# Decoder layer: query and key projection of a later element moved from the cross-attention stretch into the FFN stretch, calls rearranged

## The diff under test

Nothing is computed otherwise; calls change places in the order of every engine. In a step, the projection and rotation of element n at the start of cross attention are gone. Instead element m (two ahead of a) is normalised, transposed, projected and rotated in the stretch between cross attention and FFN, and `output_a(a)` moves from behind the first `project_down` to a place ahead of all scores. `shifted` and `weigh` of element a move some places up, the scores of element n some places down. On VectorE the maxima of n start behind the second rotation and the norm of a. The rotated pieces are stored to DRAM one step earlier. The prologue is rearranged as well. Semaphore waits follow the new order.

```diff
@@ sync step
             def step(a, b, n, m):
-                if N:
-                    store_rotated(n)
-                if A:
-                    residual_input(a)
                 if M:
                     load_x(m)
+                if A:
+                    residual_input(a)
...
+                if M:
+                    store_rotated(m)
                 if N:
                     shifts(n, 0)
                     shifts(n, 1)
@@ tensor waits
             def transpose_a(a):
-                if a == 2:
-                    pe.wait_ge(att_ok, 1)
-                elif a > 2:
-                    pe.wait_ge(s_max, H * a)
-                    pe.wait_ge(mT_ok, 2 * a - 1)
+                if a > 1:
+                    pe.wait_ge(att_ok, a - 1)
             def project(a, w):
-                    if a > 2:
-                        pe.wait_ge(mT_ok, 2 * a)
             def scores(a, g, rotated):
-                    if a == 1:
-                        pe.wait_ge(x1_ok, 1)
-                    else:
-                        pe.wait_ge(att_lo, a)
+                    pe.wait_ge(x1_ok, a)
             def output_a(a):
-                elif a < NB - 1:
-                    pe.wait_ge(s_max, H * (a + 2))
@@ tensor step (lines under `if A:`, `if N:`, `if M:`)
                 transpose_b(b, 0)
-                    project(n, 0)
+                    shifted(a, 0)
                 queries(b, 0)
-                    project(n, 1)
                 queries(b, 1)
                 queries(b, 2)
                 scores2(b, 0)
-                    shifted(a, 0)
+                    shifted(a, 1)
                 queries(b, 3)
+                    shifted(a, 2)
                 scores2(b, 1)
-                    shifted(a, 1)
+                    shifted(a, 3)
+                    weigh(a, 0)
                 transpose2(b, 0)
...
                 output2(b, 3)
-                    turn_back_a(a)
                     project_v(n)
-                    scores(n, 0, n + 1)
+                    transpose_a(m)
+                    turn_back_a(a)
+                    project(m, 0)
                 transpose_b(b, 1)
-                    scores(n, 1, n + 1)
-                    scores(n, 2, n + 1)
+                    output_a(a)
+                    project(m, 1)
                 narrow(b)
-                    scores(n, 3, n + 1)
+                    scores(n, 0, min(n + 2, NB))
                 hidden(b, 0)
-                    scores(n, 4, n + 1)
-                    transpose_max(n, 0)
+                    scores(n, 1, min(n + 2, NB))
+                    scores(n, 2, min(n + 2, NB))
                 hidden(b, 1)
-                    scores(n, 5, n + 1)
+                    scores(n, 3, min(n + 2, NB))
                 hidden(b, 2)
-                    scores(n, 6, n + 1)
                 hidden(b, 3)
-                    scores(n, 7, n + 1)
+                    scores(n, 4, min(n + 2, NB))
                 project_down(b, 0)
-                    output_a(a)
-                    transpose_max(n, 1)
-                    transpose_a(m)
+                    transpose_max(n, 0)
+                    scores(n, 5, min(n + 2, NB))
+                    scores(n, 6, min(n + 2, NB))
                 project_down(b, 1)
+                    scores(n, 7, min(n + 2, NB))
                 project_down(b, 2)
                 project_down(b, 3)
+                    transpose_max(n, 1)
@@ vector step (the same)
                 xbT_part(b, 0)
-                    rotary(n, 0)
                 queries(b, 0)
-                    rotary(n, 1)
                 mask_bias(b)
                 queries(b, 1)
+                    statistics_a(m)
...
                     attention(a)
                 residual_b(b)
                 statistics_b(b, 1)
+                    xaT_part(m)
+                norm_b(b, 1)
                     attention_lo(a)
-                norm_b(b, 1)
-                    maxima(n, 0)
-                    maxima(n, 1)
+                    rotary(m, 0)
                 xbT_part(b, 1)
-                    maxima(n, 2) ... maxima(n, 5)
+                    residual_a(a)
+                    statistics_b(a, 0)
+                    rotary(m, 1)
                 narrow_lo(b)
-                    maxima(n, 6) ... split_max(n, 1), hidden_lo(b, 0..2) between
-                    residual_a(a)
-                    statistics_b(a, 0)
-                    xaT_part(m)
-                hidden_lo(b, 3)
                     norm_b(a, 0)
+                    maxima(n, 0) ... split_max(n, 1), hidden_lo(b, 0..3) between
                     context_keys(a)
                 result(b)
```

More of the change, by code:

```diff
@@ L375, in first @@
                 weight(QKV_W)
+                weight(WK_W)
+                load_x(1)
+                trig_tables()
                 weight(CTX_W)
-                weight(WK_W)
-                trig_tables()
+                biases()
                 weight(PJ_W)
-                load_x(1)
+                weight(WO_W)
+                store_rotated(0)
                 weight(WV_W)
[L382 to L385, removed]
                 stacks(0, 0)
                 stacks(0, 1)
-                weight(WO_W)
                 residual_input(0)
+                load_x(2)
+                weight(WO2_W)
+                store_keys(0)
                 store_keys(1)
-                load_x(2)
                 store_keys(2)
+                weight(WQ_W)
                 store_keys(3)
@@ L591, in step @@
                     causal(a, 3)
+                normalise(b, 1)
+                if M:
+                    inverse_deviation(rs_a, lna_ve, lna_rs, m)
+                if A:
                     causal(a, 4)
@@ L981, in first @@
                 scores(0, 7, 2)
+                values2(0)
+                shifted(0, 0)
+                values2(1)
+                transpose_max(0, 1)
+                shifted(0, 1)
                 values2(2)
[L983 to L986, removed]
                 shifted(0, 2)
-                values2(3)
                 shifted(0, 3)
                 weigh(0, 0)
-                lora_down(1)
                 shifted(0, 4)
+                values2(3)
                 shifted(0, 5)
+                lora_down(0)
                 shifted(0, 6)
                 weigh(0, 1)
+                values2(4)
                 shifted(0, 7)
-                values2(4)
+                lora_down(1)
                 weigh(0, 2)
                 weigh(0, 3)
+                turn_a(0)
                 lora_down(2)
-                turn_a(0)
+                transpose_a(2)
+                turn_back_a(0)
                 project_v(1)
-                turn_back_a(0)
-                transpose_a(2)
+                lora_down(3)
                 output_a(0)
                 project(2, 0)
-                lora_down(3)
+                spread_largest(0)
                 transpose_b(0, 0)
@@ L1012, in first @@
                 scores(1, 0, 3)
+                scores(1, 1, 3)
                 scores2(0, 0)
                 queries(0, 2)
+                scores(1, 2, 3)
                 queries(0, 3)
-                scores(1, 1, 3)
                 scores2(0, 1)
+                scores(1, 3, 3)
                 transpose2(0, 0)
-                spread_largest(0)
-                scores(1, 2, 3)
-                scores(1, 3, 3)
                 weigh2(0, 0)
@@ L1026, in first @@
                 output2(0, 0)
+                weigh2(0, 1)
+                transpose_max(1, 0)
                 scores(1, 5, 3)
                 scores2(0, 3)
-                weigh2(0, 1)
-                transpose_max(1, 0)
-                scores(1, 6, 3)
                 transpose2(0, 2)
@@ L1034, in first @@
                 weigh2(0, 2)
+                scores(1, 6, 3)
                 scores(1, 7, 3)
@@ L1043, in first @@
                 shifted(1, 2)
+                transpose_b(0, 1)
                 shifted(1, 3)
@@ L1059, in first @@
                 project_v(2)
+                transpose_a(3)
                 turn_back_a(1)
                 hidden(0, 3)
[L1062 to L1065, removed]
+                project(3, 0)
+                output_a(1)
+                project(3, 1)
+                scores(2, 0, 4)
+                scores(2, 1, 4)
+                scores(2, 2, 4)
+                scores(2, 3, 4)
                 project_down(0, 0)
-                scores(2, 4, 3)
+                scores(2, 4, 4)
                 project_down(0, 1)
-                scores(2, 5, 3)
                 transpose_max(2, 0)
-                scores(2, 6, 3)
-                scores(2, 7, 3)
+                scores(2, 5, 4)
                 project_down(0, 2)
-                output_a(1)
+                scores(2, 6, 4)
+                scores(2, 7, 4)
+                project_down(0, 3)
                 transpose_max(2, 1)
-                transpose_a(3)
-                project_down(0, 3)
             def step(a, b, n, m):
@@ L1090, in step @@
                 if A:
```

(102 more changed lines are left out.)

252 lines of the change are left out of this document (113 added, 139 removed).

## What the kernel has to compute

```python
def attn(X, W_q, W_k, W_v, W_o):                 # 16 heads of 16, causal, rotary
    Qr, Kr = rope(X @ W_q.T), rope(X @ W_k.T)
    scores = einsum('bhqd,bhkd->bhqk', Qr, Kr) * 16 ** -0.5
    pattern = softmax(where(causal, neg, scores))
    return heads(pattern @ Vh) @ W_o.T

def xattn(Q, C, mask):                           # 16 heads of 64, 77 context rows
    ...
def ffn(h):                                      # 8-bit fake-quantised weights + LoRA of rank 16, 256 -> 1024 -> 256
    h = gelu(h @ Wq_fc.T + b_fc + 2 * (h @ A_fc.T) @ B_fc.T)
    return h @ Wq_pj.T + b_pj + 2 * (h @ A_pj.T) @ B_pj.T

x = x + attn(layernorm(x))
x = x + xattn(layernorm(x), ctx)
x = x + ffn(layernorm(x))
```

## Where the time went without the edit

| | |
|---|---|
| time, median of 3 | 664.13 us (659.54 to 668.09) |
| profiled execution | 658.99 us, span 657.2 us |
| TensorE busy | 547.2 us, 83% |
| VectorE busy | 406.4 us, 62% |
| ScalarE busy | 297.6 us, 45% |
| GpSimd busy | 193.8 us, 29% |
| granted TensorE clock, mean | 0.902 |
| longest waits of TensorE | scores for the maxima of VectorE 18.5 us; second transposes of the layer norm for its result 15.3 us; scores for their stack load 9.3 us |

### Profiler output for the unedited kernel

One profiled execution on the slowest core, in us unless ns is written; L12 is line 12 of the kernel. 1 busy time (PEld: TensorE's weight loads), 2 busy tenths in 40 slices (PEclk: granted clock), 3 DMA queues, 4 the chain that ended last, 5 costly groups with the idle time before them and its releaser, 6 DMA issues. The chain is left out here.

```text
span 657.2 us, 11993 instructions
## 1 busy us (share of the span) xinstructions
PE 547.2 (83%) x4526; PEld 463.2 (70%) x4526; DVE 406.4 (62%) x1121; ACT 297.6 (45%) x450; POOL 193.8 (29%) x284
## 2 busy tenths in 40 slices
PE   3958887869689979997999799979897989687846
PEld 3945576647577769776987688769776977487636
DVE  4557467963775588648864886478656755345432
ACT  3415422346227443654465346635563536353313
POOL 3514631343244303430253025401540114111210
PEclk9979788986799979997999699979998879988958
DMA  8691572214013300331034102320223000000000
GB/s 300 202 275 62 210 187 41 84 48 95 1 48 107 82 18 34 107 85 29 19 104 95 36 14 102 86 52 3 97 60 79 19 18 21 20 1 17 1 1 16
DMA packets 47162, 47.28 MB, mean 72 GB/s; under 512 B 14673, under 2 KB 42977, under 8 KB 47105
## 3 DMA queue, kind: packets, MB, share of 16 engines
q1 hardware_dynamic: 45600, 41.57, 22.5%
q0 software_dynamic: 1504, 4.95, 2.2%
HBM read 30.71 MB, written 15.53 MB: 70 GB/s over the span
## 5 line engine op out<-in xcount | busy, mean ns | idle before, releaser
L1636 DVE CUSTOM_DVE_ANT_0 banks<-banks,causal_qk 128x256 f32<-128x256 f32 (+1 forms) x256 | 84.0, 389 | 27.1 <-PE banks L750 26.9
L502 POOL TENSOR_TENSOR rs_b<-rs_b,half_a 128x2 f32<-128x2 f32 x16 | 12.9, 805 | 204.7 <-DVE rs_b L1580 204.7
L517 POOL TENSOR_SCALAR_AFFINE_SELECT probs<-probs 128x256 f32<-128x256 f32 x128 | 55.0, 456 | 61.4 <-ACT probs L1260 61.4
L1260 ACT ACTIVATE probs<-banks 128x768 f32<-128x768 f32 x64 | 51.8, 809 | 30.2 <-PE banks L774 29.4
L506 POOL TENSOR_TENSOR work<-work,rc 128x616 f32<-128x616 f32 x32 | 39.8, 1244 | 81.8 <-DVE rc L1725 81.8
L750 PE MATMUL banks<-k_stack,q_stack 48*128 48x256 f32 (+1 forms) x256 | 33.8, 347 | 33.5 <-DVE mneg L1636 18.5
L750 PEld LDWEIGHTS banks<-k_stack,q_stack 48*128 48x128 f32 x256 | 24.0, 227 | 46.0 <-DVE mneg L1636 18.5
L1592 DVE TENSOR_TENSOR c_lo<-banks,c_hi 128x512 fp32r<-128x512 f32 x32 | 22.1, 692 | 51.1 <-ACT c_hi L1228 50.2
L624 PE MATMUL banks<-k_hi,q_hi 128*128 128x256 f32 (+1 forms) x160 | 52.8, 330 | 0.3 <-ACT work L1214 0.3
L936 PE MATMUL banks<-xbT_hi,wfc_hi 128*128 128x256 f32 x128 | 45.7, 368 | 4.4 <-DVE up_x L1592 4.1
L624 PE MATMUL banks<-xbT_hi,wq_hi 128*128 128x256 f32 x128 | 40.0, 312 | 7.8 <-issue 7.8
(11 more groups left out here) (180 smaller groups left out, 1739.7 us busy)
## 6 DMA issues: line engine op xcount, KB each, us to landing
rot_dram<-rot_s_hi SPq DMA_DIRECT2D x16, 256.0 KB, 2.1
rot_dram<-rot_s_lo SPq DMA_DIRECT2D x16, 256.0 KB, 2.1
q_stack<-rot_dram SPq DMA_DIRECT2D x32, 128.0 KB, 2.7
k_stack<-rot_dram SPq DMA_DIRECT2D x32, 128.0 KB, 3.2
k_raw<-k_dram SPq DMA_DIRECT2D x16, 154.0 KB, 3.3
v<-v_dram SPq DMA_DIRECT2D x8, 308.0 KB
x_in<-in_x SPq DMA_DIRECT2D x8, 256.0 KB, 3.2
q_stack<-rot_dram SPq DMA_DIRECT2D x32, 64.0 KB, 2.9
```

Source lines behind the costliest of these rows:

```text
L517: last = pool.affine_select(out=diagonal, in_=diagonal, compare_op=ALU.is_ge, fill=0.0, base=0, pattern=[[0, 2], [1, P]], channel_multipli ...
L1260: act.activation(probs[:, n:n + 2, :], bank[:, 0:2, P:4 * P], ACT.Exp, scale=SCALE).then_inc(p_ok, 1)
L1636: last = dve.tensor_tensor_reduce(out=held[:, at], in0=held[:, at], in1=bias, scale=-1.0, scalar=HUGE, op0=ALU.add, op1=ALU.min, accum_out ...
```

## On the chip

Change in run time: -1.5%.

| | before | after |
|---|---|---|
| time, median | 662.5 us (659.54 to 668.09, 4 runs) | 651.81 us (649.7 to 654.34, 4 runs) |
| ratio | | 0.9847, 95% interval 0.9805 to 0.989 |
| profiled execution | 658.99 us, span 657.2 us | 654.34 us, span 652.6 us |
| mean granted clock there | 0.902 | 0.913 |

The kernel is 1.5% faster, 7 to 13 us by the interval. With a fourth execution the median before is 662.5 us, where three gave 664.13 us. The two profiled executions lie only 4.6 us apart; that of before is among its kernel's fastest and that of after is its kernel's slowest, so the two traces show less than half of the difference between the medians.

The account below looks back on a forecast made before the run. TensorE was taken to bound cross attention, VectorE the stretch between it and FFN; 3.5 us a step times six gives 21 us, prologue 0 give or take 8: 664 - 21 = 643, taken as 645 us, range 626 to 664.

Parts of the forecast that it names:

- 3.5 us a step, times six steps: Whole step: first half gains net 2.3 us, second half 1 to 2 us; sum 3.5 us, over six steps 21 us.
- the 2.3 us forecast: First half of a step: loses 3.3 us of projections, gets back about 1 us of exposed softmax latency, net 2.3 us.
- forecast 1 to 2 us shorter: Second half of a step: bound by VectorE, so it gains only 1 to 2 us.
- if the clock holds: Between cross attention and FFN: some 5 us of dense matmuls keep the clock up, doubling speed behind them, worth 3 to 4 us.
- VectorE as the bound: Second half of a step: 2.8 us rotation, residual and norm precede the maxima, which start some 8 us later; VectorE limits it.
- the strongest danger: Step start: late maxima delay shift rows and shifted scores, TensorE waits 2 to 3 us more, and the kernel ends at 670 us.

## Afterwards

### Why the prediction got the direction and missed where the time goes

The prediction said 645 us, 626 to 664; the medians are 662.5 before and 651.8 after, ratio 0.9847 (0.9805 to 0.989). Of the forecast gain of 19 us, 10.7 us came. That so much came is in part luck: the full steps, four of the six that were to bring it, brought nothing that the traces show, while the last two brought 8.3 us, where 7 us were forecast for them.

**The main cause of the outcome.** In the traces the gain lies in the last two steps, not in the full ones. Cut at the layer-norm transposes, a full step took 67.4 us in the mean in one execution of the old order and 68.1 us in another, and takes 68.4 us now. The step without a further element to project went from 68.2 to 65.7 us: its first half lost 3.4 us with the projection that now sits one step earlier, and its second half grew by 0.9 us. The first projection moved into the prologue, which did not get longer (188.65 to 187.69 us). The step with neither projection nor scores went from 64.0 to 58.2 us. Putting only that last step into the new order made the old kernel 0.81% faster (0.42 to 1.21%), some 5 us, of which its one trace shows 2.3 us in that step. The profiled executions of before and after differ by 4.6 us, the medians by 10.7 us; where the rest lies, no trace shows.

The earlier attention calls (shifted scores, softmax and weighing) are needed for the gain: with them put back to their old places the kernel took 664.0 us, ratio to before 1.003. Its trace is 10.9 us longer than that of the new kernel, with 5.9 us of that in the four full steps. So in the full steps these calls gain about 1.5 us a step, and the rest of the change costs as much again or more.

**What saves the time in the last step.** The old step began with 2.25 us in which TensorE stood still between transposes and queries, and the granted clock was 0.67 in its first 5.65 us and 0.74 in the next 6 us. Now the first shifted scores stand in that hole, the norm of a was done earlier so that VectorE's split of the keys is out of the way, the wait is 1.03 us, and the clock stays at 1.00. The first half went from 45.5 to 41.2 us, the second from 18.5 to 17.1 us. Two runs had the new attention calls in this step but the old VectorE order ahead of it. Both waited 1.8 us; in the one with only the last step changed the clock then was 0.69 and 0.72 and the first half took 44.5 us, in the one with only the attention calls changed, in all steps, the clock stayed at 1.00 and it took 42.0 us. So of the 4.3 us in the first half, 2.5 us are what the lower clock costs, and 0.9 us lie between the waits of 1.8 and 1.03 us. With the attention calls in their old places and the rest new, the wait was 1.46 us, the clock 0.99, and the half took 42.2 us. These are single traces, and whether the clock falls behind a wait of 1.8 us differed between them.

**Step that failed: 3.5 us a step, times six steps.** The forecast took all six steps as alike. Four are full; the 255 us given as the prologue contain the first of them, as the prologue ends at 189 us. These four gained nothing that the traces show, and the last two gained 2.5 and 5.8 us. In a full step the first half became 2.4 us shorter, near the 2.3 us forecast, but not because both projections left it: one still lies there. TensorE is busy for 1.8 us less and idle for 0.6 us less. The second half, forecast 1 to 2 us shorter, became 2.9 us longer, 23.3 to 26.2 us, as TensorE's idle time in it grew from 2.0 to 4.8 us: the first scores now wait for the rotation.

**Step that failed: "if the clock holds".** The prediction set 3 to 4 us for the clock against VectorE's work, and took the new dense matmuls to keep the clock up. They did, up to 372 us. Then TensorE waits 2.41 us for the second rotation before the first score group, then 0.62 and 0.83 us for maxima, and the clock falls behind them (0.57 from 375 to 378 us, then 0.50). The fall was moved and shortened, not removed: the mean clock of the half rose from 0.78 to 0.87. Sixteen repeated matmuls in that hole kept the clock at 1.00 in one second half, 0.93 in the next, and made the kernel 646.4 us, ratio to before 0.9749: more work, less time. The first scores started 6.3 us into the half with and without them, so they brought back clock and not waiting time. A full step took 66.7 us there (266.9 / 4), 1.7 us less than after and 1.4 us less than the old 68.1 us. So the clock behind the hole, not VectorE's total, kept the full steps from gaining anything. It is worth 1.7 us a step, where the forecast had 3 to 4, and with it back the gain is still under half of the 3.5 us forecast. TensorE: Matmul & The Clock Gate of the Trainium skill, in the section "HAM oscillation — how this bites in real kernels", tells of a clock that falls again and again in a kernel whose bursts of matmuls are parted by DMA waits of about 3 to 5 us, and advises to run more matmuls without a break before each such wait. The traces here agree on the direction, with 0.57 and 0.50 behind the wait and 1.00 where it was filled, but the waits were shorter than the page's, 2.41 us and two under 1 us.

**Step that held in part: VectorE as the bound.** Maxima did start about 8 us later (366.62 to 374.73 us). But VectorE was busy for only 22.3 of 26.2 us; it came near to being the limit, 22.7 of 23.8 us, only once the hole was filled. Its order, with the rotation ahead of the maxima, set the wait; its total did not set the length. The shifted scores at the head of the step, named as the strongest danger, do not appear among TensorE's waits in that step. They are a help: with the attention calls back in their old places the first half of a full step was 1.0 us longer.

**What the three moves are worth.** Relative to the kernel before: attention calls alone 0.997 (0.993 to 1.001); output product with its norm alone 1.019; projection and output product together 1.003; projection and attention calls with the output product still late 1.018; all three 0.985. The projection alone, and the output product with the attention calls, were not run. The value of one move hangs on the others: attention calls at 0.997 and the other two together at 1.003 would add up to 1.000, not 0.985. With the projection gone from the head of the step, the shifted scores can fill the wait behind the transposes. With a late output product the norm is late at the step's boundary: TensorE waited 2.92 us for it there and then 1.81 us for its split, and went on at clock 0.50, 71.2 us a step. Why the output product alone costs so much is not shown: its second half runs at clock 0.74, and TensorE waits in a step 1.9 us for maxima (three waits), 1.7 us for the norm and 1.1 us for a split.

### What to carry to other kernels

When work is moved into an idle stretch, ask what the first instruction behind it then waits for: the thin stretch may only move, and the clock falls with it. Price a step's waits together with the clock of the microseconds behind them, and count the steps by cutting the trace at one recurring instruction before multiplying by them. In a pipeline over elements, look at the last steps apart: they have fewer calls to fill a wait, so a moved call can gain there what it doesn't gain in the full steps.

### What the runs showed of the hardware that was not expected

A filler of 16 matmuls for each element, each pass repeating a result already there, shortened the whole kernel by 5 us (651.8 to 646.4 us by the medians; all four executions lie below all four of the kernel without it).

With the same wait of 1.8 us and the same calls on TensorE, the granted clock of the next 42 to 45 us was 0.92 in one kernel and 1.00 in another, 44.5 against 42.0 us.

VectorE's smallest instruction can be slow beside GpSimd. The 128x2 tensor_scalar that adds the norm's epsilon took 0.17 us in each of its 16 uses before. In the kernel after it starts at 370.74 us, inside GpSimd's subtraction of two SBUF tiles (370.52 to 371.78 us), and ends at 371.81 us, 1.07 us later:

```profile
L1580 DVE TENSOR_SCALAR rs_b<-mv_b x16: 169/169/170, 92.1 to 630.9; 128x2 f32<-128x2 f32 x16
```

```profile
L1578 DVE TENSOR_SCALAR rs_b<-mv_b x16: 168/169/1077, 93.6 to 627.5; 128x2 f32<-128x2 f32 x16
```

(minimum, median and maximum in ns, of before and then after). The same happens in all four full steps (1.07 to 1.08 us). It stands ahead of the second rotation, so by my estimate up to 1.07 - 0.17 = 0.9 us of the 2.41 us wait comes from it. SBUF — State Buffer of the Trainium skill says, in the section "Who interferes with whom", that VectorE in a 2-port mode and GpSimd share a port pair, which the instruction that starts first holds to its end while the other is fully blocked. The end 0.03 us after GpSimd's agrees with that; in which mode the small instruction ran is not in the trace. With the output product and its norm moved behind the maxima, the small instruction no longer stood beside the rotation, and none of its 16 uses took over 0.17 us. The first scores then started 4.5 instead of 6.3 us into the half, but the residual and statistics had moved too, so how much of that is its share stays open.
